# Output bias through the denominator rows of the output matmul, and the second half's compression behind the first half's transposed scores

## The diff under test

The bias becomes a 65th row of the stack of small weights. The matrix that meets it (the fourth block of columns) holds 4/32 for the first 16 of the denominator's rows and 2/32 for the other 16, and the high and low split of the output weights gets a sign in 8 of those rows, so that the output matmul adds the denominator times the bias, and the division leaves the bias. The separate load of the bias, its product with the gate and add_bias go. The first rsqrt on GpSimd comes ahead of wsum. The modulation column ca comes ahead of sa, the bias of the compression enters between the tiles of project_c(0), and the product of the output weights follows it. In the first half's attention, project_c(1) moves behind the third transposed scores, transpose_c(1) behind the last attend, output(0) ahead of project_qkv(1), and three warming matmuls go. On VectorE, compress(1) and normc(1) move behind all four low parts of the probabilities, and residual1(0) takes its four tiles at once.

```diff
--- before.py
+++ after.py
@@ -27,6 +27,7 @@
 P = 128
 T, D = 1024, 256
 DLAT, DC = 64, 32
+ROWS = DLAT + 1
 FF = 2048
 TILES = T // P
 HALF = 512
@@ -92,9 +93,8 @@
         xres = sb("xres", [P, TILES, D])
         wmod_sb = sb("wmod_sb", [P, KT, 6 * D])
         c_sb = sb("c_sb", [P, KT])
-        a64 = sb("a64", [DLAT, A_N])
+        a64 = sb("a64", [ROWS, A_N])
         a32 = sb("a32", [DC, B_N])
-        bout_sb = sb("bout_sb", [P, D])
         cst = sb("cst", [P, C_N])
 
         W = under("W", [P, GROUPS, 2, WORDS])
@@ -113,9 +113,8 @@
         mods = sb("mods", [P, M_N])
         ga_t = sb("ga_t", [P, 2, D])
         ga_b = sb("ga_b", [P, D])
-        gab = sb("gab", [P, D])
         gb_b = sb("gb_b", [P, D])
-        wsum = sb("wsum", [DLAT, D])
+        wsum = sb("wsum", [ROWS, D])
         wo = sb("wo", [P, D])
         wo_hi = sb("wo_hi", [P, D], F32R)
         WOS = sb("WOS", [P, OW], F32R)
@@ -327,7 +326,6 @@
             act.dma_start(c_sb[:], c_col).then_inc(c_in, 16)
             act.dma_start(a64[:], attn64).then_inc(a64_in, 16)
             act.dma_start(a32[:], attn32).then_inc(a32_in, 16)
-            act.dma_start(bout_sb[:], b_out.unsqueeze(0).to_broadcast([P, D])).then_inc(bout_in, 16)
 
 
             act.wait_ge(c_in, 16)
@@ -470,27 +468,15 @@
                 pool.wait_ge(var_ready[k], 1)
                 pool.tensor_tensor(rstd[:, k, :], var[:, k, :], power[:], ALU.pow).then_inc(rstd_ready[k], 1)
 
-            def add_bias(h):
-
-                pool.wait_ge(gab_ready, 1)
-                pool.wait_ge(x1n_ready, HT * (h + 1))
-                for j in range(HT):
-                    xt = xres[:, HT * h + j, :]
-                    last = pool.tensor_tensor(xt, xt, gab[:], ALU.add)
-                last.then_inc(xres_ready, 1)
-
-
+            rsqrt(N_LN1)
             pool.wait_ge(a64_in, 16)
             pool.tensor_tensor(wsum[:], a64[:, A_KV:A_KV + D], a64[:, A_OUT:A_OUT + D], ALU.add).then_inc(wsum_ready, 1)
-            rsqrt(N_LN1)
             pool.wait_ge(cst_in, 16)
             pool.tensor_copy(identb[:], ident).then_inc(bf_ready, 1)
             pool.tensor_copy(maskb[:].rearrange("p m n -> p (m n)"), cst[:, C_MASK:C_MASK + 2 * P]).then_inc(bf_ready, 1)
             rsqrt(N_LN1 + 1)
             rsqrt(N_LNC)
-            add_bias(0)
             rsqrt(N_LNC + 1)
-            add_bias(1)
 
             weights_low(pool, 0, range(2), w_lo_pool)
             rsqrt(N_LN2)
@@ -616,7 +602,7 @@
                                          ALU.mult, ALU.add).then_inc(o_ready, 1)
 
             def residual1(h, tiles):
-                dve.wait_ge(xres_ready, h + 1)
+                dve.wait_ge(x1n_ready, HT * (h + 1))
                 for j in tiles:
                     i = HT * h + j
                     dve.wait_ge(ao_done, i + 1)
@@ -723,19 +709,25 @@
             dve.wait_ge(t1_done, 1)
             dve.tensor_copy(xnT[:, 1, :], bank(1)).then_inc(t1_ready, 1)
 
-            dve.wait_ge(moda_done, 1)
-            dve.tensor_copy(mods[:, M_SA:M_SA + KT], bank(MODA_B)[:, M_SA:M_SA + KT]).then_inc(sa_ready, 1)
+            dve.wait_ge(ca_done, 1)
             link(dve.tensor_scalar(mods[:, M_CA:M_CA + KT], bank(MODA_B)[:, M_CA:M_CA + KT], 1.0, None, ALU.add))
             for k in range(KT):
                 dve.tensor_scalar(wcm[:, k, :], wcc[:, k, :], mods[:, M_CA + k:M_CA + k + 1], None,
                                   ALU.mult).then_inc(wcm_ready, 1)
-
-            def gate_floor(dst, src, tmp):
+            dve.wait_ge(sa_done, 1)
+            dve.tensor_copy(mods[:, M_SA:M_SA + KT], bank(WO_B)[:, M_SA:M_SA + KT]).then_inc(sa_ready, 1)
+
+            def gate_floor(dst, src, tmp, done=None):
 
                 link(dve.tensor_scalar(tmp[:, 0, :], src, 0.0, 2.0, ALU.is_ge, ALU.mult))
                 link(dve.tensor_scalar(tmp[:, 0, :], tmp[:, 0, :], -1.0, None, ALU.add))
                 link(dve.tensor_tensor(tmp[:, 1, :], src, tmp[:, 0, :], ALU.mult))
-                link(dve.scalar_tensor_tensor(dst, tmp[:, 1, :], 0.25, tmp[:, 0, :], ALU.max, ALU.mult))
+                last = dve.scalar_tensor_tensor(dst, tmp[:, 1, :], 0.25, tmp[:, 0, :], ALU.max, ALU.mult)
+                if done is None:
+                    link(last)
+                else:
+                    last.then_inc(done, 1)
+                    dve.wait_ge(done, 1)
 
             stats1(1)
             dve.wait_ge(bias_done, 1)
@@ -748,9 +740,7 @@
             decode(0, 1, 3)
             rotate(0)
             dve.wait_ge(ga_done, 1)
-            gate_floor(ga_b[:], bank(GA_B, D), ga_t)
-            dve.wait_ge(bout_in, 16)
-            dve.tensor_tensor(gab[:], ga_b[:], bout_sb[:], ALU.mult).then_inc(gab_ready, 1)
+            gate_floor(ga_b[:], bank(GA_B, D), ga_t, ga_ready)
             split_v(0)
             split_qk(0)
             dve.wait_ge(wo_done, 1)
@@ -763,21 +753,18 @@
             modb = bank(GA_B)[:, D:D + M_N]
             dve.tensor_copy(mods[:, M_SB:M_SB + KT], modb[:, M_SB:M_SB + KT]).then_inc(modb_ready, 1)
             dve.tensor_scalar(mods[:, M_CB:M_CB + KT], modb[:, M_CB:M_CB + KT], 1.0, None, ALU.add).then_inc(modb_ready, 1)
+            decode(0, 3)
+            probs_low(dve, 0, 0, HT)
             compress(1)
             normc(1)
-            decode(0, 3)
-            probs_low(dve, 0, 0, 1)
+            decode(1, 0, 2)
+            out_stack(0)
             gamma_beta(1)
-            probs_low(dve, 0, 1, 3)
-            decode(1, 0, 2)
-            probs_low(dve, 0, 3, HT)
             decode(1, 2, 3)
-            out_stack(0)
             rotate(1)
             split_v(1)
-            residual1(0, range(HT - 1))
+            residual1(0, range(HT))
             split_qk(1)
-            residual1(0, (HT - 1,))
             row_max(1, 0, len(pieces(1)))
             stats2(0)
             probs_low(dve, 1, 0, 1)
@@ -846,7 +833,7 @@
                 pe.wait_ge(cst_in, 16)
                 if h == 1:
                     pe.wait_ge(wcm_ready, KT)
-                    pe.wait_ge(gab_ready, 1)
+                    pe.wait_ge(ga_ready, 1)
                 for j in range(HT):
                     pe.wait_ge(x1n_ready, HT * h + j + 1)
                     for k in range(KT):
@@ -864,22 +851,22 @@
 
             pe.wait_ge(a64_in, 16)
             for k in range(KT):
-                last = mm(bank(WC_B)[:, DC * k:DC * (k + 1)], a64[:, A_KV + P * k:A_KV + P * (k + 1)],
-                          a64[:, A_CMP:A_CMP + DC])
+                last = mm(bank(WC_B)[:, DC * k:DC * (k + 1)], a64[0:DLAT, A_KV + P * k:A_KV + P * (k + 1)],
+                          a64[0:DLAT, A_CMP:A_CMP + DC])
             last.then_inc(wc_done, 1)
-            pe.wait_ge(wsum_ready, 1)
-            mm(bank(WO_B, D), a64[:, A_LAT:A_LAT + 4 * DC], wsum[:]).then_inc(wo_done, 1)
             stay_warm(0, 3)
             transpose1(0)
             pe.wait_ge(silu_ready, 1)
             pe.wait_ge(wmod_in[0], 16)
-            mod_columns(bank(MODA_B)[:, M_SA:M_SA + KT], SA, False)
-            mod_columns(bank(MODA_B)[:, M_CA:M_CA + KT], CA, False).then_inc(moda_done, 1)
+            mod_columns(bank(MODA_B)[:, M_CA:M_CA + KT], CA, False).then_inc(ca_done, 1)
+            mod_columns(bank(WO_B)[:, M_SA:M_SA + KT], SA, False).then_inc(sa_done, 1)
 
             def project_c(h):
                 pe.wait_ge(wcm_ready, KT)
                 pe.wait_ge(t1_ready, KT * (h + 1))
                 for j in range(HT):
+                    if h == 0 and j == 2:
+                        bias_row()
                     last = products(ps[:, 4 * h + 2, DC * j:DC * (j + 1)],
                                     [(xnT[:, k, P * j:P * (j + 1)], wcm[:, k, :]) for k in range(KT)])
                 last.then_inc(c_done, 1)
@@ -1023,10 +1010,14 @@
                         ins.then_inc(half_done, 1)
                 ins.then_inc(down_done, 1)
 
-            pe.wait_ge(sa_ready, 1)
-            products(bank(WC_B)[:, 64:64 + DC], [(mods[:, M_SA + k:M_SA + k + 1].to_broadcast([P, P]), wcc[:, k, :])
-                                               for k in range(KT)]).then_inc(bias_done, 1)
+            def bias_row():
+                pe.wait_ge(sa_ready, 1)
+                products(bank(WC_B)[:, 64:64 + DC], [(mods[:, M_SA + k:M_SA + k + 1].to_broadcast([P, P]), wcc[:, k, :])
+                                                   for k in range(KT)]).then_inc(bias_done, 1)
+
             project_c(0)
+            pe.wait_ge(wsum_ready, 1)
+            mm(bank(WO_B, D), a64[:, A_LAT:A_LAT + 4 * DC], wsum[:]).then_inc(wo_done, 1)
             pe.wait_ge(wmod_in[1], 16)
             products(bank(GA_B, D), [(silu[:, k:k + 1].to_broadcast([P, P]), wmod_sb[:, k, GA * D:(GA + 1) * D])
                                    for k in range(KT)]).then_inc(ga_done, 1)
@@ -1042,20 +1033,19 @@
             for m, vec in ((M_SB, SB), (M_CB, CB)):
                 last = mod_columns(bank(GA_B)[:, D + m:D + m + KT], vec, True)
             last.then_inc(modb_done, 1)
```

(24 more changed lines are left out.)

## What the kernel has to compute

```python
sa, ca, ga, sb, cb, gb = (silu(c) @ wmod).reshape(...)        # six vectors of 256
ga = sign(ga) * maximum(abs(ga), 0.25)                        # gb alike
h = layernorm(x) * (1 + ca) + sa
x = x + ga * attn(h)
h = layernorm(x) * (1 + cb) + sb
x = x + gb * ffn(h)

def attn(x):
    c = (x @ W_to_kv.T) @ W_compress.T                        # 1024 x 32
    ch = layernorm(c) * ln_gamma + ln_beta
    q = ch @ W_q_comp.T
    k, v = split(ch @ W_kv_comp.T)
    q, k = rope(q), rope(k)
    a = softmax(causal(q @ k.T / sqrt(32)))
    z = (a @ v) @ W_comp2lat.T
    return z @ W_to_kv + z @ W_out_res.T + b_out_res
```

## Baseline

| | us |
|---|---|
| time, median of 3 runs | 222.61 (222.12 to 225.29) |
| span of the profiled execution | 221.7 |
| TensorE matmul busy | 200.2 (90%) |
| TensorE weight load busy | 159.1 (72%) |
| VectorE busy | 140.5 (63%) |
| ScalarE busy | 73.6 (33%) |
| GpSimd busy | 31.2 (14%) |
| add_bias on GpSimd, 8 instructions | 7.6 |
| gab, the product of gate and bias on VectorE | 0.42 |
| warming matmuls up to 75 us, 43 of them | 13.8 |
| decode steps 0 and 1 of the second group, VectorE | 0.54 each |
| gamma_beta(1), VectorE | 0.79 |
| wsum on GpSimd, at 7.24 us, ahead of the first rsqrt | 0.72 |

### Its profile

The page is one execution under the profiler, slowest core; times in us unless marked ns, Lnnn a source line. Parts: engine busy times, 40 slices in busy tenths (PEclk is TensorE's granted clock), DMA queues, the critical chain, the costliest instruction groups (busy, mean ns, idle before and its releaser), DMA issues. The chain is left out here.

```text
span 221.7 us, 2912 instructions
## 1 busy us (share of the span) xinstructions
PE 200.2 (90%) x1061; PEld 159.1 (72%) x1064; DVE 140.5 (63%) x267; ACT 73.6 (33%) x119; POOL 31.2 (14%) x36
## 2 busy tenths in 40 slices
PE   7799898799587878999999998989999999999991
PEld 2394595665365657877878786878788888888891
DVE  1667957868699589889898886255733233233234
ACT  2000404141458561442633532532232332332320
POOL 4412417214152720000000001000000000000000
PEclk9985985599999969999999999999999999999997
DMA  6999765400000000000000000000200000000002
GB/s 188 328 326 226 212 217 181 149 3 0 0 0 0 1 0 3 0 1 0 3 0 0 0 3 0 0 0 3 89 7 0 3 0 0 0 3 0 0 0 95
DMA packets 5644, 11.31 MB, mean 51 GB/s; under 512 B 544, under 2 KB 2752, under 8 KB 5632
## 3 DMA queue, kind: packets, MB, share of 16 engines
q1 hardware_dynamic: 5216, 10.82, 16.0%
q10 hardware_dynamic: 416, 0.33, 0.5%
HBM read 10.09 MB, written 1.05 MB: 50 GB/s over the span
## 5 line engine op out<-in xcount | busy, mean ns | idle before, releaser
L828 PE MATMUL ps<-H,WH 128*128 128x512 f32 x256 | 78.3, 404 | 6.9 <-DVE wmod_sb L690 2.6
L828 PEld LDWEIGHTS ps<-H,WH 128*128 128x128 f32 x256 | 45.9, 190 | 19.0 <-DVE wmod_sb L690 5.2
L828 PE MATMUL ps<-WH,IS 128*128 128x256 f32 x256 | 45.6, 281 | 0.2 <-DVE wmod_sb L700 0.2
L412 ACT ACTIVATE IS<-wmod_sb 128x512 fp32r<-128x512 f32 x32 | 20.2, 632 | 72.6 <-PE ps L828 36.7
L828 PE MATMUL ps<-H,WL 128*128 128x512 f32 x128 | 40.9, 401 | 0.0
L828 PEld LDWEIGHTS ps<-WH,IS 128*128 128x128 f32 x256 | 38.6, 188 | 2.9 <-issue 0.6
L690 DVE TENSOR_TENSOR wmod_sb<-ps,wmod_sb 128x512 f32<-128x512 f32 x32 | 22.1, 689 | 28.8 <-PE ps L828 19.9
L295 DVE TENSOR_TENSOR IS<-wmod_sb,IS 128x512 fp32r<-128x512 f32 x32 | 22.1, 691 | 28.1 <-ACT IS L412 25.5
L828 PEld LDWEIGHTS ps<-H,WL 128*128 128x128 f32 x128 | 24.6, 192 | 6.1
L828 PE MATMUL ps<-WL,IS 128*128 128x256 f32 x128 | 25.5, 280 | 0.0
L406 ACT ACTIVATE wmod_sb<-ps 128x512 f32<-128x512 f32 x32 | 19.0, 593 | 16.2 <-PE ps L828 16.2
(11 more groups left out here) (116 smaller groups left out, 200.8 us busy)
## 6 DMA issues: line engine op xcount, KB each, us to landing
W<-packed SPq DMA_DIRECT2D x8, 384.0 KB
W<-scales SPq DMA_DIRECT2D x8, 384.0 KB
xres<-x SPq DMA_DIRECT2D x2, 512.0 KB, 6.1
wmod_sb<-wmod SPq DMA_DIRECT2D x1, 1024.0 KB, 10.1
out<-xres SPq DMA_DIRECT2D x4, 256.0 KB, 2.2
wmod_sb<-wmod SPq DMA_DIRECT2D x1, 512.0 KB, 6.8
rope_sb<-rope SPq DMA_DIRECT2D x1, 512.0 KB, 10.6
cst<-consts SPq DMA_DIRECT2D x1, 322.0 KB, 4.9
```

Of the source, the lines that this page charges most:

```text
L412: act.activation(IS[:, b, 0, :], inter[:, b, :], ACT.Copy).then_inc(i_hi, 1)
L828: return pe.matmul(o, lhsT, rhs, start=start, stop=stop)
```

## Forecast, written ahead of the run

No single engine but a chain of TensorE, ScalarE, VectorE, GpSimd bounds up to about 57 us. Gains 0.3 + 2.75 - 3.2 + 1.4 + 1.06 + 0.5, some 2 given back: about 1 us net, 222.6 to 221.6 us, range 219.6 to 223.3.

## Measured

Slower: a run takes 2.5% more time than it did.

| | before | after |
|---|---|---|
| median time, us | 222.72 (222.12 to 225.29) | 229.81 (228.63 to 229.97) |
| span of the profiled execution, us | 221.7 | 228.0 |
| mean granted clock of TensorE over the span | 0.940 | 0.906 |
| VectorE busy, us | 140.5 | 138.9 |
| GpSimd busy, us | 31.2 | 23.7 |

The changed kernel is slower: ratio 1.0249, 95% interval 1.0183 to 1.0314. The interval leaves open whether the loss is over 2%; that it is a loss is clear. The work that was to go did go, as the busy times show. The mean granted clock is what stands out.

The account below looks back on a forecast made before the run.

Parts of the forecast that it names:

- The start: At the kernel's start, norm1(0) about 1.0 us sooner; most of it swallowed, perhaps 0.3 us left for the dropped broadcast.
- the wait for the first packed group of weights: At the start, VectorE waits for this group, whose 0.56 us decode step from 19.84 us precedes gamma_beta(0); swallows the gain.
- Moving project_c(1): In the first half's attention, project_c(1) leaves its place ahead of max_rows(0); transposed scores come about 2.75 us sooner.
- project_c(1)'s price at its new place: Ahead of attend(0, 0), where TensorE idled 1.4 us, project_c(1) at half clock was estimated at 3.2 us.
- the fourth low part: End of the first half's low parts on VectorE: forecast near 40.2 us instead of 42.33 us.
- VectorE's chain: Behind the last low part, compress(1) through gamma_beta delays project_qkv(1) to 45.4 us, against 45.10 us; some 2 us given back.
- output(0), now ahead of project_qkv(1), as hidden: Between the halves, output(0) moved ahead of project_qkv(1) was taken to add no time.
- a gain of 1.06 us: In the first half's attention, taking out transpose_c(1) and the warming matmuls was counted as 1.06 us gained.
- the forecast's own rival: Half clock lasts past 45 us through project_c's short matmuls, stretching project_qkv(1) and stack_qk(1): 224 us; no separate chance given.
- Dropping add_bias: Removing 4.79 us of GpSimd work frees some 0.5 us on VectorE instructions that ran beside it.

## Afterwards

### Why the prediction was wrong

The forecast was 221.6 us, 219.6 to 223.3 us; the kernel took 229.81 us against 222.72 us. The main cause is TensorE's clock behind the new order of the second half's compression. This order makes TensorE stand idle while VectorE and GpSimd compress the second half, 1.15 us and 0.56 us just behind the first half's attention. In the changed kernel the granted clock stays at 0.50, the 1.2 GHz level, up to 55.7 us, where it was back at 1.00 (2.4 GHz) at 45.1 us before. Putting the old order back, with the new start and bias kept, gave a ratio of 0.997 (0.992 to 1.002). Filling the waits with six warming matmuls, and changing nothing else, brought the ratio from 1.025 (1.018 to 1.031) to 1.002 (0.996 to 1.007).

- **The start was to gain 0.3 us.** It lost 1.65 us in the profiles: the first half's K starts at 28.40 us instead of 26.75 us. The forecast had the wait for the first packed group of weights swallow the rest of the gain; that did not hold. That group was decoded at 20.12 us, 0.28 us later than before, but gamma_beta(0), which needs TensorE's transposes, then waited 1.50 us for them; TensorE's clock had fallen at 11.3 us instead of 14.4 us. Also, wsum on GpSimd now ran beside the first normalization, whose longest tile took 0.80 us instead of 0.49 us. The loss is not a fixed one: the four kernels with the new start reached that K at 26.91 to 29.52 us, and the three with the old start at 26.75, 27.38 and 28.50 us. Putting the old start back under the new order still gave 1.021 (1.010 to 1.033), while the new start under the old order gave 0.997, so the start isn't what made the kernel slower.
- **Moving project_c(1), the second half's projection to 32 columns, behind the third transposed scores was to bring these scores 2.75 us sooner.** From the first K to the first transposed scores it is 6.80 us after and 9.07 us before: 2.27 us. This step was right but for size.
- **project_c(1)'s price at its new place, ahead of the first attend matmuls, was put at 3.2 us.** It took 3.57 us, all at half clock, against 2.75 us before. From the first K, attend(0, 0) starts 1.24 us sooner, so this gain was real, and the fourth low part 1.23 us sooner, where the forecast had 2.1 us.
- **Some 2 us was to be given back on VectorE's chain.** That size held. With the waits filled, the stage from attend(0, 0) to the second half's K takes 13.55 us, 11.53 us before: 2.02 us. The forecast listed this chain correctly (compress, power, normc, two decode steps, out_stack, gamma_beta) but treated it only as a later start of project_qkv(1). It also took output(0), now ahead of project_qkv(1), as hidden. With the waits filled it was: project_qkv(1) began 0.06 us behind gamma_beta(1). In the changed kernel, with the output matmuls at half clock (1.23 us), it began 0.51 us behind.
- **The step that failed most: what TensorE does during this chain.** The forecast counted the warming matmuls and transpose_c(1) taken out of the attention as a gain of 1.06 us, put the effect on the clock at nothing in its sum, and never asked what stood in TensorE's queue while it waited. Of the 5.76 us that the stage grew, 5.76 - 2.02 = 3.7 us is gone with the waits filled. With VectorE's compress(1) moved ahead of the fourth low part, which removes the larger wait, the ratio is 1.009 (1.005 to 1.014).
- **The clock was the forecast's own rival, mis-sized.** It named the half clock lasting past 45 us, at 224 us, but laid it to project_c's short matmuls, now in the middle of it. In the run with the waits filled these stand where the change put them, and there the clock rose at 42.7 us and stayed up, so their place alone doesn't keep it low. The price, too, is larger: q and k projection 2.07 us against 1.12, stacking 3.15 against 1.88, and the v projection and warming matmuls in between, 1.75 us for eight small matmuls against 0.97.
- **Dropping add_bias was to free 0.5 us.** With the old order and without add_bias, the decode step beside it took 1.75 us instead of 2.28 us and the first low part 0.68 us instead of 1.21 us; TensorE's wait for that low part was 0.41 us instead of 1.39 us. So it freed about 1 us at this place, in one execution of each. The Trainium skill's "GPSIMD Engine Reference", section "Specifications", says that GpSimd's SBUF interfaces are shared with VectorE, with contention for VectorE instructions in a two-port mode or with two SBUF inputs. These two instructions agree, 0.53 us slower each beside GpSimd; gamma_beta, which reads PSUM, took 0.79 us either way.

The Trainium skill's "TensorE: Matmul & The Clock Gate", section "What's actually happening", says that half rate is the default and that activity releases the full one. The traces agree: the clock rose at 45.1 us in the kernel before, behind 5 us of attention and warming matmuls with hardly a gap, and in the changed kernel, where the same 44 to 48 us held 2.29 us of TensorE work, it did not. The same section says that the hardware's measuring does not restart with the kernel, so that the moment of a change differs from run to run. Each kernel here has one profile, but three kernels that differ only in their start are in line with it: behind the same order of calls the clock stayed low in the changed kernel, and it rose at 42.2 and 43.2 us and fell again at 45.6 and 46.6 us in those with the old start and with ten warming matmuls at the start. All three took about as long in this stage, 17.29, 16.50 and 16.56 us.

What is open: what makes the clock fall. With compress(1) moved ahead, it fell at 47.4 us although TensorE was busy for 3.52 us of 44 to 48 us; with the waits filled, it stayed up with 3.02 us of these 4 us busy. The warming matmuls are also dense work, and no run here separates that from the shorter waits. Open too are the moment at which the clock first falls, 11.3 to 13.3 us in the kernels that share the new start and 11.5 to 15.7 us in those with the old one, and whether the 1.79 us that TensorE idles ahead of the first transposes has a part in it. Ten warming matmuls there gave an early first K in the one profiled execution, and a time that can't be told from the change's.

### What to carry to other kernels

When work leaves TensorE's queue ahead of a short wait, or a longer chain on another engine comes between two of its bursts, price the matmuls behind the wait at both clock levels, not just the wait. Warming matmuls in a queue are no free time to be reclaimed: look at what each of them stood in front of. A move that closes a wait of 1.39 us and opens two of together 1.7 us cost 2.5% here, and six matmuls on zeros took it back.

### What the hardware showed that was not expected

In the kernel with the new order and the old start, two waits of TensorE, 1.15 and 0.98 us with a 0.61 us burst between them, were followed by a fall of the granted clock from 1.00 to 0.50 some 0.5 us after the second, and the next 6.8 us ran at half clock. With 0.49 and 0.55 us of idle time left by the warming matmuls it stayed at 1.00. But with one wait of 0.61 us, and TensorE busy for 2.96 of the 3.12 us from its end on, it fell as well, in the kernel with compress(1) ahead of the fourth low part.

The new start took 26.91 to 29.52 us to its first K in four kernels, as the clock fell at 11.3 to 13.3 us and rose at 20.1 to 22.2 us; in the slowest it was low again from 25.6 to 29.0 us. A difference of 1 us in the start of one trace is therefore no evidence on an edit there.
